# Cross-attention with the key halves on two partition groups

## The edit

Keys 0 to 511 of a head now lie on partitions 0 to 47 and keys 512 to 1,023 on partitions 64 to 111, with a copy of the queries on each group and the two rows of maxima behind each. A score product is a pair of products over 48 partitions each, one for each group, into the two halves of a double bank, and VectorE takes the maximum of 1,024 elements in one reduction. The products for the exponentials are such pairs too. The value products of a unit come in two batches instead of four, from a ring of 16 tiles of exponentials. The turn back multiplies by a matrix that adds the halves, in place of the identity and VectorE's addition. The loads have another layout (nine for each unit, before seven), there are six slots for the stacks, and the keys of the first six units are loaded ahead of the queries. The main parts of the diff:

```diff
--- before.py
+++ after.py
-SLOTS = {"self": 6, "cross": 4}
+SLOTS = 6
 ONES = 96
+GROUPS = (0, 64)
+CROWS = 3 * CHD
+CSTEPS = 2 * TB
...
+def cross_attention_steps():
+    lead = CSTEPS + 5
+    n = UNITS * CSTEPS
+    steps = []
+    for x in range(n + lead + 3):
+        todo = []
+        y = x - lead
+        def at(what, since, arg=0):
+            u, r = divmod(since, CSTEPS)
+            if r == 0 and 0 <= u < UNITS:
+                todo.append((what, u, arg))
+        at("max_parts", x - CSTEPS)
+        if x < n:
+            todo.append(("scores", x // CSTEPS, x % CSTEPS))
+        if 0 <= y < n:
+            todo.append(("probs", y // CSTEPS, y % CSTEPS))
+        at("max_rows", x - CSTEPS - 1)
+        last = UNITS - 1
+        if y - 12 < CSTEPS * last:
+            at("turn_back", y - 12)
+        at("values", y - 4, 0)
+        at("values", y - 8, 1)
+        if y == CSTEPS * last + 9:
+            todo.append(("turn_back", last, 0))
+        if y == CSTEPS * (PAIRS - 1) + 16:
+            todo.append(("context", 0, 0))
+        if y == CSTEPS * last + 10:
+            todo.append(("context", 1, 0))
         steps.append(todo)
     return steps
...
-    cq_scr = scratch("cq_scr", [2, C, B * L])
-    ck_scr = scratch("ck_scr", [2, C, B * M])
+    cq_scr = scratch("cq_scr", [NH, 2, CHD, B * L])
+    ck_scr = scratch("ck_scr", [NH, 2, CHD, B * M])
...
-        for kind, n_k in (("self", L), ("cross", M)):
-            size = (2 * L + 2 * n_k) * 4
-            q_stacks[kind] = [sb_at(f"q_{kind}{s}", [P, 2, L], F32R, area_a + s * size) for s in range(SLOTS[kind])]
-            k_stacks[kind] = [sb_at(f"k_{kind}{s}", [P, 2, n_k], F32R, area_a + s * size + 2 * L * 4) for s in range(SLOTS[kind])]
-            v_stacks[kind] = [sb_at(f"v_{kind}{s}", [P, 512], F32, v_at[s]) for s in range(SLOTS[kind])]
+        for kind in ("self", "cross"):
+            q_stacks[kind] = [sb_at(f"q_{kind}{s}", [P, 2, L], F32R, area_a + 8 * s * KB) for s in range(SLOTS)]
+            k_stacks[kind] = [sb_at(f"k_{kind}{s}", [P, 2, L], F32R, area_a + (8 * s + 4) * KB) for s in range(SLOTS)]
+            v_stacks[kind] = [sb_at(f"v_{kind}{s}", [P, 512], F32, v_at[s]) for s in range(SLOTS)]
         probs = sb_at("probs", [P, 4, 2, L], F32, area_b)
+        add_halves = sb_at("add_halves", [P, 2, 2 * CHD], F32, rot_at)
+        cprobs = [sb_at(f"cprobs{i}", [P, n, L], F32, at)
+                  for i, (n, at) in enumerate(((8, area_b), (4, actT_hi_at + 8 * KB), (4, actT_lo_at + 8 * KB)))]
...
-                                    j, i, h = n // (2 * TB), n // 2 % TB, n % 2
-                                    product = (kind, "S", u, j, i, h)
-                                    acc = claim(pe, product, work_bank())
-                                    mm = pe.matmul(acc[:, :], qs[0:ONES, j, i * P:(i + 1) * P],
-                                                   ks[0:ONES, j, h * L:(h + 1) * L], start=True, stop=True)
...
-                            elif r % 2:
-                                for j in range(2):
-                                    for h in range(2):
-                                        mm = pe.matmul(acc[(2 * j + h) * 32:(2 * j + h + 1) * 32, :],
-                                                       vs[:, (2 * (r - 1 + h) + j) * 32:(2 * (r - 1 + h) + j + 1) * 32],
...
+            turns = [0]
+            def turn_bank():
+                turns[0] += 1
+                return (W0, W1, A1)[turns[0] % 3]
+            def attend_cross():
+                for todo in cross_steps:
+                    for what, u, r in todo:
+                        slot, use = slot_of[("cross", u)]
+                        qs, ks, vs = q_stacks["cross"][slot], k_stacks["cross"][slot], v_stacks["cross"][slot]
+                        if what == "scores":
+                            if r == 0:
+                                pe.wait_ge(stack_in[slot], stack_full[("cross", u)])
+                            j, i = divmod(r, TB)
+                            product = ("cross", "S", u, j, i)
+                            acc = claim(pe, product, (PR0, PR1)[r % 2])
+                            for h, g in enumerate(GROUPS):
+                                mm = pe.matmul(acc[:, h, :], qs[g:g + CROWS, j, i * P:(i + 1) * P], ks[g:g + CROWS, j, :],
+                                               start=True, stop=True)
+                            fill_done(mm, product)
+                        elif what == "probs":
+                            if r == 0:
+                                pe.wait_ge(rows_in[slot], 16 * 2 * (use + 1))
+                            c, j = divmod(r, 2)
+                            for h, g in enumerate(GROUPS):
+                                product = ("cross", "T", u, r, h)
+                                acc = claim(pe, product, turn_bank())
+                                mm = pe.matmul(acc[:, :], ks[g:g + CROWS + 2, j, c * P:(c + 1) * P],
+                                               qs[g:g + CROWS + 2, j, :], start=True, stop=True)
+                                fill_done(mm, product)
+                        elif what == "max_rows":
+                            turn_rows("cross", u, turn_bank())
+                        elif what == "values":
+                            product = ("cross", "PV", u)
+                            if r == 0:
+                                claim(pe, product, A0)
+                            acc = banks[A0]
+                            for c in (2 * r, 2 * r + 1):
+                                for j in range(2):
+                                    for h in range(2):
+                                        wait_emptied(pe, ("cross", "T", u, 2 * c + j, h))
+                            for c in (2 * r, 2 * r + 1):
+                                for j in range(2):
+                                    for h in range(2):
+                                        block_no = 2 * (c + TB * h) + j
+                                        mm = pe.matmul(acc[(2 * j + h) * 32:(2 * j + h + 1) * 32, :],
+                                                       vs[:, block_no * 32:(block_no + 1) * 32],
+                                                       cross_prob(u, 2 * c + j, h), start=(c == 0), stop=(c == TB - 1))
+                            if r == 0:
+                                mm.then_inc(half_values_done, 1)
+                            else:
+                                fill_done(mm, product)
+                        elif what == "turn_back":
+                            wait_emptied(pe, ("cross", "PV", u))
+                            product = ("cross", "PVT", u)
+                            acc = claim(pe, product, turn_bank())
                             for i in range(TB):
-                                product = (kind, "ctxT", u, i)
-                                acc = claim(pe, product, work_bank())
-                                for k in range(nk):
-                                    mm = pe.transpose(acc[:, k * P:(k + 1) * P], src[:, i, k * P:(k + 1) * P], ident[:, :])
-                                fill_done(mm, product)
-            attend("self", self_steps, TB)
+                                mm = pe.matmul(acc[:, i * 64:(i + 1) * 64], pv_out[:, u % 2, i * P:(i + 1) * P],
+                                               add_halves[:, :, :].rearrange("p j d -> p (j d)"), start=True, stop=True)
+                            fill_done(mm, product)
+                        elif what == "context":
+                            turn_heads("cross", u, cheads_out, KC, turn_bank)
...
+            def attend_cross():
+                scale = 1.0 / np.sqrt(CHD)
+                for todo in cross_steps:
+                    for what, u, r in todo:
+                        if what == "max_rows":
+                            rows_of_maxima("cross", u)
+                        elif what == "probs":
+                            if r == 0 and u >= 1:
+                                act.wait_ge(half_values_done, u)
+                            if r == TB and u >= 1:
+                                wait_filled(act, ("cross", "PV", u - 1))
+                            for h in range(2):
+                                acc = wait_filled(act, ("cross", "T", u, r, h))
+                                free(act.activation(cross_prob(u, r, h), acc[:, :], ACT.Exp, scale=scale),
+                                     ("cross", "T", u, r, h))
+                        elif what == "values" and r == 1:
+                            take_values("cross", u)
...
-                                v5 = acc[:, :].rearrange("p (i j h d) -> p i j h d", i=TB, j=2, h=2)
-                                sums = odd_sum[:, u % 2, :, :, :]
-                                link(dve.tensor_copy(sums, v5[:, :, :, 1, 0:CHD + 1]))
-                                ins = dve.tensor_tensor(sums, v5[:, :, :, 0, 0:CHD + 1], sums, ALU.add)
-                                free(ins, (kind, "PVT", u))
```

(164 more changed lines are left out.)

308 lines of the change are left out of this document (141 added, 167 removed).

## The program it belongs to

```python
ci = rms_norm(hidden_states, ln_post_cross_w)
cq = heads(ci @ cq_w, NH, CHD)              # B=2, NH=16, L=512, CHD=16
ck, cv = jnp.split(encoder_outputs @ ckv_w, 2, axis=-1)   # 1024 rows each
ck, cv = (heads(ck, NH, CHD), heads(cv, NH, CHD))
cctx = sdpa(cq, ck, cv, causal=False)       # softmax(q k^T / 4) v in float32
cctx = cctx.transpose(0, 2, 1, 3).reshape(b, l, CC)
hidden_states = hidden_states + cctx @ cdense_w
```

## The kernel as it stood

| | |
|---|---|
| Time, median of 3 | 1097.19 us |
| Profiled execution | 1098.05 us, span 1096.2 us |
| TensorE busy | 977.5 us (89%) |
| VectorE busy | 547.0 us (50%) |
| ScalarE busy | 422.8 us (39%) |
| First score product of cross-attention | 388.9 us |
| Last turn of its results starts | near 640 us |

### One profiled run, no edit

The page is one execution under the profiler, slowest core; times in us unless marked ns, Lnnn a source line. Parts: engine busy times, 40 slices in busy tenths (PEclk is TensorE's granted clock), DMA queues, the critical chain, the costliest instruction groups (busy, mean ns, idle before and its releaser), DMA issues. The chain is left out here.

```text
span 1096.2 us, 14310 instructions
## 1 busy us (share of the span) xinstructions
PE 977.5 (89%) x5028; PEld 713.8 (65%) x5028; DVE 547.0 (50%) x999; ACT 422.8 (39%) x836; POOL 206.6 (19%) x205
## 2 busy tenths in 40 slices
PE   6779974999999799799999989999999886889996
PEld 5658863556556654455555458999998775667775
DVE  4355453455444477778788553222224433445543
ACT  3434220444453216566666753121113222343331
POOL 2675440005156200400000011212103000000000
PEclk9889995899899969999999989999999998699999
DMA  9933469455400472744333040102021231010000
GB/s 327 345 109 113 131 176 219 113 146 133 101 21 1 89 114 36 156 64 59 59 61 44 1 173 1 51 1 87 1 87 42 93 121 36 6 39 11 20 20 29
DMA packets 86696, 94.17 MB, mean 86 GB/s; under 512 B 22600, under 2 KB 60564, under 8 KB 86612
## 3 DMA queue, kind: packets, MB, share of 16 engines
q1 hardware_dynamic: 86432, 92.95, 32.6%
q0 software_dynamic: 128, 0.10, 0.0%
q10 hardware_dynamic: 52, 0.01, 0.0%
HBM read 67.61 MB, written 25.17 MB: 85 GB/s over the span
## 5 line engine op out<-in xcount | busy, mean ns | idle before, releaser
L1099 ACT ACTIVATE probs<-pair 128x512 f32<-128x512 f32 (+3 forms) x384 | 182.2, 546 | 145.8 <-PE pair L677 84.6
L504 PE MATMUL pair<-ff_hi,actT_hi 128*128 128x384 f32 (+1 forms) x280 | 98.8, 353 | 7.4 <-PEq L837 7.4
L505 PE MATMUL pair<-ff_lo,actT_hi 128*128 128x384 f32 (+1 forms) x280 | 98.4, 351 | 0.0
L506 PE MATMUL pair<-ff_hi,actT_lo 128*128 128x384 f32 (+1 forms) x280 | 98.3, 351 | 0.0
L1514 DVE TENSOR_TENSOR hid<-pair,silu_g 128x384 f32<-128x384 f32 (+1 forms) x40 | 20.7, 517 | 146.1 <-ACT silu_g L1141 146.1
L1141 ACT ACTIVATE silu_g<-pair 128x384 f32<-128x384 f32 (+1 forms) x40 | 18.3, 458 | 195.0 <-PE pair L506 195.0
L674 PE MATMUL pair<-q_cross,k_cross 98*128 98x512 f32 x256 | 88.0, 425 | 4.2 <-DMA q_cross<-stage_hi 2.6
L1419 DVE TENSOR_REDUCE half_max<-work 128x1 f32<-128x512 f32 x128 | 83.9, 683 | 11.4 <-PE work L657 11.4
L696 PE MATMUL acc<-probs,v_cross 128*32 128x512 f32 x512 | 69.0, 607 | 6.1 <-ACT probs L1099 1.1
L674 PEld LDWEIGHTS pair<-q_cross,k_cross 98*128 98x128 f32 x256 | 48.9, 193 | 32.3 <-ACT probs L1099 17.5
L1689 POOL TENSOR_TENSOR ff_lo<-ff_raw,ff_hi 128x1536 fp32r<-128x1536 f32 (+3 forms) x13 | 38.4, 2956 | 146.2 <-ACT ff_hi L990 146.2
(11 more groups left out here) (333 smaller groups left out, 2258.4 us busy)
## 6 DMA issues: line engine op xcount, KB each, us to landing
q_self<-q_scr SPq DMA_DIRECT2D x48, 128.0 KB, 3.1
k_self<-k_scr SPq DMA_DIRECT2D x48, 128.0 KB, 3.2
k_cross<-ck_scr SPq DMA_DIRECT2D x48, 128.0 KB, 3.9
cv_scr<-cv_tile SPq DMA_DIRECT2D x8, 512.0 KB, 6.7
v_scr<-v_tile SPq DMA_DIRECT2D x8, 512.0 KB, 3.1
v_self<-v_scr SPq DMA_DIRECT2D x16, 256.0 KB, 3.7
v_cross<-cv_scr SPq DMA_DIRECT2D x16, 256.0 KB, 5.2
q_cross<-cq_scr SPq DMA_DIRECT2D x48, 64.0 KB, 3.4
```

Of the source, the lines that this page charges most:

```text
L504: pe.matmul(acc, s_hi, m_hi, start=first, stop=False)
L505: pe.matmul(acc, s_hi, m_lo, start=False, stop=False)
L506: return pe.matmul(acc, s_lo, m_hi, start=False, stop=last)
L1099: free(act.activation(probs[:, n % 4, j, first:L], acc[:, first:L], ACT.Exp, scale=scale), (kind, "T", u, r, j))
```

## On the chip

New time over old: 1.036, so slower.

The changed kernel takes 1138.04 us, the median of four runs (1127.61 to 1142.39), against 1097.95 us of four runs of the kernel before. The ratio is 1.036, with a 95% interval of 1.0298 to 1.0421: slower by 3.6%, where 4% faster was forecast. The profiled execution took 1140.17 us, its span is 1138.3 us. In all that follows a ratio is formed only from runs within 1.5% of the fastest of their kernel, which leaves out two of four runs with 48-row scores and one of four with value products by one quad.

The account below looks back on a forecast made before the run. TensorE was taken to bound cross-attention, with VectorE close behind. Steps of 13 at 1.25, 115 at 1.5 and 16 at 1.15 us gave 207 us instead of 251, 44 less: 1053 us, range 1028 to 1080.

Parts of the forecast that it names:

- the other side: Cross-attention: tiles don't overlap, TensorE's clock falls, products take twice as long, a unit 15 us, about 1120 us; slower 0.07.
- a clock of 0.59: TensorE's clock at 389 to 406 us, before the change, cited as the sign that waiting on VectorE lowers it.
- TensorE's need: Cross-attention, per unit of eight steps: 13.6 - 3.4 - 1.5 = 8.7 us, 9 to 10 with new waits.
- Side by side: Score and exponential products in 64-row tiles run two together, about 0.25 us a pair: 4.0 us a unit, from 7.4.
- three banks: Cross-attention: three banks for the exponentials, beside two for scores, with three engines near 10 us a unit.
- the forecast of 2.2: Cross-attention: a value batch of twice the length takes 2.2 us and stops scores longer than the banks cover.
- A second term: Cross-attention's 115 middle steps: 1.5 us a step, in units of eight steps, against 1.70 us a step before.
- 1.13 forecast: VectorE: one reduction of 1,024 elements takes 1.13 us, so 9.1 us a unit instead of 9.6.
- the 10.1 us of its work: VectorE's need per cross-attention unit, with the adding of halves and the minimum gone.
- 16 us until the first exponentials: Cross-attention's lead-in: 13 steps at 1.25 us each.
- 18 us for the last 16 steps: End of cross-attention: 16 steps at 1.15 us each.

## Afterwards

### Why the prediction was wrong

**The main cause: the clock.** The kernel took 1138 us instead of 1098 because TensorE's granted clock went up and down in cross-attention, 0.77 on average between 410 and 630 us against 0.99 before. It was at its lower level (1.2 GHz) just when most of the large value batches came (a batch is two quads, a quad four value products side by side). A batch takes 1.92 us at full clock; 25 of 32 took 3.16 to 3.64, and what they took above 1.92 adds up to 38 us, of the 42.8 us by which the stage ended later. The turns back of slow units (1.80 us instead of 1.08) and the turns of the maxima (1.01 instead of 0.60) add 13, and 16 units that are 0.7 us shorter at full clock (13.2 against 13.9) take about 11 away. The sum, 40 us, is an estimate: it takes every such microsecond as one on the path that ends last.

**What brings the clock down: the stretches between the batches.** With score and exponential products on two partition groups, TensorE has four pairs of score products and eight products for the exponentials in the 4.2 us between two batches. Pairs can start 0.23 us apart, so all of them would need about 2 us, an estimate. In between it waits for VectorE's 1.2 us reductions and for exponentials. Four runs separate this from its rivals. With the score products issued twice, which fills just these stretches, the clock was 0.93 and the time fell to 1113 us. With about the same amount of work added inside the first value batch of a unit the clock stayed at 0.80 and the time rose to 1158 us. With four batches of one quad, so 2.0 us between two, and no work added, the clock was 0.93 and the time 1101.5 us. The large batches in the kernel before, whose products fill the time between batches, kept the clock at 0.98 and took 1089.4 us, 0.5% less than it. That the pairs and the large batches do it together is thus shown. The rule by which the chip decides isn't: the same work ran a whole unit at full clock from 520 to 533 us, and in a run of the kernel before with its score products over 48 rows the clock stayed at 0.50 from 480 to 500 us with TensorE recorded as busy for all of it.

No wait of TensorE in the slow unit is long: from 492.10 to 496.27 us it counts as busy for 3.87 of 4.17 us. The Trainium skill, "TensorE: Matmul & The Clock Gate", section "A second HAM failure mode: psum-queue depth-cycling", tells of a kernel in which TensorE's micro-idles between groups of products were frequent enough to make the clock oscillate between its two levels. The trace agrees, with a granted clock of 0.50, 1.00, 0.50 and 1.00 in four stretches from 486 to 503 us, and 17.4 and 13.2 us for units of the same work.

**Named as the other side, and weighed at 7%.** The prediction gave a falling clock as the way to a slower kernel, but tied it to tiles that don't overlap, and put a unit at 15 us and the time at about 1120 us. It had the sign before it, a clock of 0.59 in the 17 us in which only score products run and TensorE waits for reductions, and used it for this branch alone. The step that failed is this one: TensorE's need was cut from 13.6 to 8.7 us a unit and the clock was left at 1.0 in the sum; the runs showed 0.77, units of 17.4 us where it had 12.0, and 38 us lost in the batches alone. A TensorE that is made to wait more must be checked for the level its clock will have.

**Side by side: right for the scores, only in part for the exponentials.** The forecast had both kinds of product in pairs. Two score products of 48 rows start together, and a pair takes 0.50 us where one product takes 0.40. Of the 128 pairs for the exponentials 57 start within 0.1 us of each other in the trace, and in 56 the two starts are 0.2 us or more apart; one such second product (at 493.73 us, 0.61 us behind the first) starts only when ScalarE has emptied a bank. The forecast had three banks for them and took every pair as together. Value batches of two quads take 1.92 us at full clock, near the forecast of 2.2.

**A second term was too small: a unit at full clock takes 13.2 us, 12.0 were forecast.** VectorE's reductions over 1,024 elements cost what was taken (four in 4.62 us, 1.14 apart; 1.13 forecast). What was too small is the wait for the scores: VectorE stood idle for 1.75 and 1.20 us in one fast unit, ahead of the first reductions behind each batch, 2.95 us together, where 12.0 less the 10.1 us of its work left 1.9. Between 520.95 and 524.41 us TensorE turned the maxima and the values and ran a batch, with no score in between, while two score banks feed VectorE for 2.4 us. So even with the clock held the change would have given some 11 us and not 44, an estimate from 0.7 us in each of 16 units. The run that held the clock by batches of one quad bears this out: 13.5 us a unit at full clock, and 0.9984 of the time before. The forecast's 16 us until the first exponentials held (16.2). Its 18 us for the last 16 steps did not: 35 us lie between the last score product (647.2 us) and the end, 26 before, with four batches slowed to 3.24 us or more.

### What to carry to other kernels

Packing products side by side shortens TensorE's work but not the kernel when another engine sets the pace, and here it took away the steady stream that kept the clock up: by estimate 7.4 us of products in a unit became 4, and 25 of 32 batches ran at or near half speed. Before such a change, look at what TensorE will do between two dense groups, not at its busy share (92% between 460 and 520 us both times), and spread the dense groups so that no long thin stretch is left: with the same work in four batches instead of two the loss of 3.6% was gone. If the mean clock of a stage changes, compare units at full clock and slow units separately; they have different causes.
